# A weight load and a query transfer change their places in the front of a gated cross-attention block

### What does this kernel compute?

```python
def reference(x, ctx, ...):
    # cross-attention: queries from layernorm(x), keys and values from ctx, in batches of 128 rows
    q = layernorm(x) @ Wq + bq
    kv = ctx @ Wkv + bkv                      # split into 16 heads of 8 features
    attn = softmax(q @ k.T * 8 ** -0.5)       # per head
    x = x + tanh(g_xattn) * ((attn @ v) @ Wout + bout)
    # mixture of experts: top 2 of 8 by a softmax of layernorm(x) @ Wg.T
    h = layernorm(x) @ W1[e].T + b1[e]        # every expert e is computed, W1[e] is 512 x 128
    a, b = split(h)
    return x + tanh(g_ffn) * sum(comb[e] * ((a * sigmoid(b)) @ Wo.T + bo))
```

### What was edited?

SyncE issues the second weight chunk after the first row of maxima instead of before it. The second high query piece of the first batch is issued by ScalarE, on its own queue, right after ScalarE has written the high part; SyncE leaves that piece out for the first batch. Bytes, engines' arithmetic and the layout in memory are the same.

```diff
@@ queries_stacked(n), SyncE
                 stack_piece(q_stack, 0, q_hi, n, q_stacked)
-                stack_piece(q_stack, 1, q_hi, n, q_stacked)
+                if n > 0:
+                    stack_piece(q_stack, 1, q_hi, n, q_stacked)
                 sp.wait_ge(dve_q_low, n + 1)
                 stack_piece(q_stack, 2, q_lo, n, q_stacked)
@@ SyncE's program
             queries_stacked(1)
+            maxima_stacked(0)
             w1_in(1)
-            maxima_stacked(0)
             maxima_stacked(1)
@@ ScalarE's program
             queries_high(0)
+            act.wait_ge(pool_q_zeroed, 1)
+            act.wait_ge(act_q_high, 1)
+            act.dma_start(q_stack[1:128:4, :, 0:2, :].rearrange("p g t c -> p g (t c)").bitcast(fp32),
+                          flat(q_hi[:, 0:2, :]).bitcast(fp32)).then_inc(q_stacked[0], 16)
             act.wait_ge(dve_v_zeroed, 1)
             keys_high(1)
```

### What did one profiled run look like?

The page is one execution under the profiler, slowest core; times in us unless marked ns, Lnnn a source line. Parts: engine busy times, 40 slices in busy tenths (PEclk is TensorE's granted clock), DMA queues, the critical chain, the costliest instruction groups (busy, mean ns, idle before and its releaser), DMA issues.

```text
span 136.0 us, 2688 instructions
## 1 busy us (share of the span) xinstructions
PE 114.0 (84%) x913; PEld 83.9 (62%) x913; DVE 88.6 (65%) x262; ACT 68.0 (50%) x147; POOL 80.2 (59%) x98
## 2 busy tenths in 40 slices
PE   6977889899999996597897997869519998999932
PEld 2554547667678674465675875558318786888821
DVE  6666992656867683751477679557970667786780
ACT  5757445867558461586659644314500345254510
POOL 8589943197959849059442693963700397756510
PEclk9999999999999999999999999999965899999996
DMA  4997683984500000000000000000000000000001
GB/s 114 340 387 264 192 273 126 355 284 110 225 8 2 0 7 0 2 0 0 7 0 0 0 5 2 0 0 19 0 0 19 19 5 2 19 19 0 22 0 39
DMA packets 6221, 9.76 MB, mean 72 GB/s; under 512 B 704, under 2 KB 3904, under 8 KB 6208
## 3 DMA queue, kind: packets, MB, share of 16 engines
q1 hardware_dynamic: 5920, 9.07, 19.8%
q10 hardware_dynamic: 288, 0.52, 1.3%
HBM read 5.85 MB, written 0.52 MB: 47 GB/s over the span
## 4 chain that ended last, share of the span: by engine, by line
PE 49%; POOL 14%; DVE 13%; issue 10%; ACT 6%; DMA 4%; SPq 2%; POOLq 0%; ACTq 0%; DVEq 0%
PE ps L1076 7%; PE ps L1046 7%; POOL gacc L393 6%; PE ps L1048 6%; PE ps L1047 6%; PE ps L949 5%; PE ps L988 4%; PE ps L972 4%; DVE gl L768 3%; DMA q_stack<-max_row 3%; DVE neg_max L676 3%; SPq L283 2%; POOL xs L412 2%; PE ps L1061 2%; POOL xn L386 2%
## 5 line engine op out<-in xcount | busy, mean ns | idle before, releaser
L393 POOL TENSOR_TENSOR gacc<-gacc,gl 128x256 f32<-128x256 f32 x38 | 28.5, 752 | 30.9 <-DVE gl L768 27.8
L768 DVE SCALAR_TENSOR_TENSOR gl<-ps,comb,sig 128x256 f32<-128x256 f32 x56 | 24.7, 476 | 13.0 <-ACT sig L533 7.1
L533 ACT ACTIVATE sig<-ps 128x512 f32<-128x512 f32 (+1 forms) x27 | 15.7, 583 | 31.5 <-PE ps L1048 30.0
L1046 PE MATMUL ps<-w_hi,q_hi 128*128 128x512 f32 x64 | 28.1, 438 | 3.4 <-ACT max_row L493 1.4
L1048 PE MATMUL ps<-w_hi,q_lo 128*128 128x512 f32 x64 | 25.9, 405 | 0.0
L1047 PE MATMUL ps<-w_lo,q_hi 128*128 128x512 f32 x64 | 25.8, 403 | 0.0
L676 DVE TENSOR_REDUCE neg_max<-ps 128x8 f32<-128x1024 f32 x16 | 19.3, 1221 | 8.1 <-PE ps L949 8.1
L474 ACT ACTIVATE probs<-ps 128x1024 f32<-128x1024 f32 x16 | 16.4, 1022 | 6.2 <-PE ps L972 6.2
L1046 PEld LDWEIGHTS ps<-w_hi,q_hi 128*128 128x128 f32 x64 | 12.6, 197 | 6.5 <-issue 3.0
L1048 PEld LDWEIGHTS ps<-w_hi,q_lo 128*128 128x128 f32 x64 | 12.4, 194 | 2.9
L1076 PE MATMUL ps<-idle 128*128 128x512 bf16 x43 | 13.1, 421 | 1.2 <-DVE idle L803 1.2
(11 more groups left out here) (115 smaller groups left out, 185.4 us busy)
## 6 DMA issues: line engine op xcount, KB each, us to landing
w<-in_w1t SPq DMA_DIRECT2D x4, 512.0 KB, 4.5
w1l<-in_w1s SPq DMA_DIRECT2D x4, 512.0 KB, 5.9
cts<-in_ctx ACTq DMA_DIRECT2D x2, 256.0 KB, 3.7
k_stack<-k_hi SPq DMA_DIRECT2D x4, 128.0 KB, 2.7
q_stack<-q_hi SPq DMA_DIRECT2D x4, 128.0 KB, 2.3
k_stack<-k_hi SPq DMA_DIRECT2D x2, 256.0 KB, 2.4
q_stack<-q_hi SPq DMA_DIRECT2D x2, 256.0 KB, 2.5
out<-y SPq DMA_DIRECT2D x8, 64.0 KB, 1.5
```

What stands on the lines that cost most here:

```text
L393: nc.gpsimd.tensor_tensor(gacc[:, t % 2, :], gacc[:, t % 2, :], gl[:, e - 1, :], ALU.add).then_inc(pool_experts_added, 1)
L533: nc.scalar.activation(sig[:, n % 3, e[0]:e[1], :], ps[:, b + e[0]:b + e[1], HH:H2], ACT.Sigmoid).then_inc(act_sigmoids, 1)
L768: nc.vector.scalar_tensor_tensor(dst, ps[:, pair_bank(n) + e % 2, 0:HH], comb[:, t, e:e + 1], sig[:, n % 3, e % 2, :], ALU.mult, ALU.mult) ...
L1046: mm(o, x_hi[:, t, :], w_hi[:, e, :], start=True, stop=False)
```

### How fast was the old version?

| what | before |
|---|---|
| time, median of three runs | 138.72 us (138.67 to 156.72) |
| the profiled execution's own time | 137.82 us |
| its span | 136.0 us |
| TensorE matmul busy | 114.0 us, 84% of the span |
| VectorE, GpSimd, ScalarE busy | 88.6, 80.2, 68.0 us |
| chain that ended last, largest shares | TensorE 49%, GpSimd 14%, VectorE 13%, issue 10% |
| on that chain, transfers of `max_row` into `q_stack` | 3% |
| transfers on SyncE's queue | 9.07 MB, 19.8% of 16 engines' span |
| transfers on ScalarE's queue | 0.52 MB, 1.3% |

### What did the forecast say?

Bound, where the change acts, by transfers TensorE waits for, not arithmetic: 0.23 + 0.79, about 1.0 us, less a little for transfers queued behind the weights, so 0.9 us off 138.72, giving 137.8 us, range 136.7 to 139.1.

### What happened to the run time?

The kernel now needs 8.8% more time.

| | before | changed |
|---|---|---|
| first measurement, each execution | 138.67, 138.72, 156.72, 163.05 us | 150.89, 150.92, 157.13, 158.44 us |
| ratio of the comparison, 95% interval | | 1.088 (1.0834 to 1.0927): slower |
| span of the profiled execution | 136.0 us | 156.7 us |
| its mean granted TensorE clock | 0.967 | 0.797 |
| first scores to first experts, in the profile | 31.68 us | 50.50 us |

The ratio compares, for each kernel, the executions near its own fastest: 138.7 us at a mean clock of 0.967 in the profile, against 150.9 us at 0.856. The profile of the changed kernel is of its 158.44 us execution; of the 150.9 us ones only the span (149.1 us) and the mean clock are known.

What follows compares the result with a forecast made beforehand.

Steps and rivals of the forecast that it cites:

- The row of maxima, 0.79 us: First scores: the 8 KB row, issued ahead of the weights, lands before the fillers end, freeing 0.79 us of idle TensorE.
- The query piece, 0.23 us: First score matmuls: one issue less on SyncE sends the low piece about 0.6 us earlier; only 0.23 us can be gained.
- No new stall from the later weights: Weight chunk lands about 2 us later; GpSimd's next step waits for ScalarE's softmax anyway, so no new stall.
- The gain reaches the end: After the first scores the chain runs through TensorE, so nearly all of about 1.0 us should reach the end.
- the term for the clock, 2.3 us: Shifted work may bring one more stretch at 0.55 clock, losing some 2.3 us: about 140.1 us; slower by over 2%: 0.05.

### Why was the prediction wrong?

**Main cause.** The measured 1.088 is TensorE's granted clock. In the compared executions of the kernel before it was high through the attention stage (mean 0.967 in the profile), and in those of the changed kernel the mean was 0.856. In the changed kernel's profile (158.44 us) the clock is 0.50 from about 24.7 to 79 us, and the stretch from the first scores to the first expert matmul takes 50.50 us instead of 31.68. For the 150.9 us executions, which left no trace, the sums agree: (1 - 0.856) / 0.5 of 149.1 us is 42.9 us at half clock, 33.9 us more than the 9.0 us of the kernel before, for about 13 us of longer span; the profiled one has 54.6 us more for 20.7 us. That is 0.39 and 0.38 us lost for each microsecond at half clock. The long executions of the kernel before lose 0.39 to 0.46 us by the same sum, and the nearest of them in clock (0.857) took 153.64 us. At an equal clock the changed kernel is thus no slower; the 1.088 compares two outcomes of the clock, not two kernels.

**The row of maxima, 0.79 us: right in its mechanism, its size one draw of several.** The forecast was that the 8 KB row, sent ahead of the 1 MB of weights, lands before the fillers end. The first scores then had no transfer to wait for and came at 19.98 us instead of 20.67. But the wait that goes was 0.79 us in the profiled execution only: in three other traces with the old order of the transfers (two fillers more, two fillers less, only the query piece moved) it was 0, 0.84 and 0.36 us.

**The query piece, 0.23 us: not shown, and small.** The forecast was that one issue less on SyncE's queue sends the low piece about 0.6 us earlier and frees this wait. In the profile it was issued 0.61 us earlier and landed 0.16 us later, since it took 3.02 us instead of 2.25; TensorE waited 0.28 us instead of 0.23. One pair of traces settles little, though: TensorE waited 0.23 to 1.03 us for the low piece in the four traces in which SyncE issues every piece, and 0.28, 0.46 and 1.14 us or not at all (four times) in the seven in which ScalarE issues one. With this transfer moved alone, the one execution that kept its clock took 138.41 us, within the 137.79 to 140.92 us of the kernel before.

**No new stall from the later weights: right. The gain reaches the end: not shown.** GpSimd took the weights up 2.9 us later (24.03 instead of 21.14). With the weight order changed alone, the stretch from first scores to first experts was 31.69 us against 31.68, and the kernel took 137.49 and 138.22 us where it kept its clock, a ratio of 0.9936 (0.9875 to 0.9997). The whole change took 137.06, 137.09, 137.93 and 139.37 us in the four executions of sixteen that kept it, median 137.5; the eighteen such executions of the kernel before have a median of 138.6. The forecast of 137.8 us lies among these times, but in part by luck. The 137.49 us execution reached its first experts 0.48 us later than the kernel before and was ahead only at the end, with 3.4 us at half clock in the expert stage instead of 6.8; its mean clock was 0.979, as in the executions at 137.06 and 137.09 us. The one at 137.93 us had 0.966, and the kernel before took 137.79 to 138.91 us at 0.966 or 0.967.

**The step that failed: the term for the clock, 2.3 us.** It was put as one more stretch of 5 us at 0.55 of the clock, like the one of the kernel before at 102 to 107 us, and given little weight: 0.05 for slower by over 2%. That stretch is in the expert stage, where the clock was back at 1.00 by 107 us. In the attention stage it did not come back: it stayed at 0.50 for some 54 us, through 15 us stretches in which TensorE was recorded as busy for 15.00 us, until full-size expert matmuls ran. The term measured 18.8 us in the attention stage alone (50.50 - 31.68), not 2.3, and the compared executions are 12.2 us apart (150.9 and 138.7 us). A short stretch of the kind foreseen does occur, and costs about what was foreseen: with the clock at half for 3.4 us in the front the changed kernel took 1.6 us longer to its first experts. What was missing is the fall that lasts through a whole stage. The chance was mis-sized as well: the three times of the kernel before (138.67, 138.72 and 156.72 us) were there to be read, and 18 us between identical runs were the sign that the profile shows only one outcome of several.

**What the change has to do with the fall.** Not settled. The kernel before loses its clock too, in 15 of 33 executions, and then takes 153.64 to 164.67 us. The changed kernel lost it in 12 of 16; equal odds would give so many about once in 20 times, and about once in 6 without the four executions that raised the question. Two filler matmuls more in the front, with the change's transfers as they are, left 3 of 10 lost. So TensorE's work in the front may weigh on the odds, and the change may, by moving this work; holding the first scores back to their old place kept the clock only 1 time in 4, but there the profiled fall came at 19 us, before the edit acted. The start of the front differs from execution to execution, but does not sort them: the first score matmuls started at 13.09 to 14.01 us in the five traces in which the clock stayed down through the attention stage, and at 12.93 to 14.26 us in the six others. What is ruled out is that the new order of transfers costs the 12 us in itself. Why the clock falls in one execution and not in the next stays open.

The Trainium skill, page "TensorE: Matmul & The Clock Gate", Part 1, says that the throttled state is the default and that activity releases it, with two levels, 1.2 and 2.4 GHz. The traces agree on the levels: 0.50 and 1.00, and mixtures only where a stretch holds a change. They do not show that work alone releases it: TensorE was recorded as busy for 15.00 of 15.00 us at 0.50. The same part says that the monitor runs free and is not reset when a kernel starts, so that the moment of a change depends on its phase at the start. That would make it a draw; no run here sets the phase, so this is not shown.

### What carries over to other kernels?

A spread of times between identical runs is part of the profile of before: compare the mean clock of each execution before you price a change of half a microsecond, since the profile shows one outcome of the draw. A wait in one trace is a draw too: here the same wait was 0.79, 0.84, 0.36 and 0 us in four traces. The price of a fall of the clock can be that of a whole stage at half clock, not of one short stretch. Compare kernels among executions that kept the clock, and count separately how often each keeps it.

### What did the runs show of the hardware?

TensorE can be recorded as busy all the time and stay at half clock: 15.00 us of 15.00, at 0.50, twice in a row (36 to 51 and 51 to 66 us). Nor did the fall need a long idle gap: from 20 to 24 us, ahead of the fall at 24.7 us, TensorE was busy 2.00 and 1.61 us of 2.00. The clock came back within 4 us in one execution of the changed kernel, which took 139.37 us, and after some 54 us in another, which took 158.44 us. In the five traces in which it stayed down through the attention stage it fell at 19.0 to 27.5 us and came back 3.1 to 8.9 us behind the first expert matmul, never ahead of it. And two fillers more in the front cost no time: with them it is 31.69 us from the first scores to the first experts, without them 31.68.
